# Destination ids spread by a matmul of ones in the second edge loop of a graph network

**Profiler page.** How to read it: one execution, slowest core, us unless ns; L and a number is a source line. 1 busy time by engine, 2 the same in 40 slices (tenths; PEclk the granted TensorE clock), 3 DMA queues, 4 the chain that set the end, 5 groups by cost and what they waited for, 6 DMA issues and landing times. The chain is left out here.

```text
span 9544.5 us, 209517 instructions
## 1 busy us (share of the span) xinstructions
PE 7741.5 (81%) x44836; PEld 6099.8 (64%) x45251; DVE 8045.5 (84%) x20383; ACT 6239.5 (65%) x18922; POOL 6378.6 (67%) x5685
## 2 busy tenths in 40 slices
PE   0838888888888888888888888498888888888845
PEld 0528888788788787887787787244555555555534
DVE  3559999999999999999999999455888888887844
ACT  2428888888888888888888888222555555555521
POOL 0477777777777777777777776432777777776756
PEclk9999999999999999999999999555889888988977
DMA  5324444444444444444444443211787777887753
GB/s 185 110 73 113 111 110 112 110 110 112 109 112 111 110 112 111 110 112 110 111 111 109 112 112 98 90 48 53 252 256 253 254 255 256 256 254 248 256 142 95
DMA packets 1028439, 1374.42 MB, mean 144 GB/s; under 512 B 258787, under 2 KB 714726, under 8 KB 1026342
## 3 DMA queue, kind: packets, MB, share of 16 engines
q0 software_dynamic: 268480, 460.88, 20.3%
q1 hardware_dynamic: 416998, 440.07, 15.7%
q10 hardware_dynamic: 342912, 472.92, 13.7%
HBM read 843.20 MB, written 529.96 MB: 144 GB/s over the span
## 5 line engine op out<-in xcount | busy, mean ns | idle before, releaser
L702 POOL DMA_INDIRECT feat<-src_table,e_pack x1664 | 2071.7, 1245 | 902.5 <-issue 458.1
L1578 POOL DMA_INDIRECT m_gs<-conv_table,m_pack x1664 | 1799.1, 1081 | 837.7 <-issue 594.4
L702 POOL DMA_INDIRECT feat_d<-dst_table,e_pack x1664 | 1835.2, 1103 | 507.1 <-issue 504.3
L1689 PE MATMUL bank<-m_mid,m_eq 128*128 128x384 f32 x3328 | 1401.5, 572 | 0.0
L1689 PEld LDWEIGHTS bank<-m_mid,m_eq 128*128 128x128 f32 x3328 | 696.9, 220 | 537.2 <-issue 283.4
L1028 PE MATMUL bank<-ident,stg 128*128 128x128 f32 (+1 forms) x4992 | 744.9, 308 | 279.6 <-DVE stg L742 279.6
L921 ACT ACTIVATE st<-bank 128x512 f32<-128x512 f32 (+1 forms) x1248 | 670.6, 592 | 439.7 <-PE bank L1028 346.5
L950 PE MATMUL bank<-ha,eq 128*128 128x164 f32 x3328 | 617.7, 332 | 347.7 <-issue 345.2
L1661 ACT ACTIVATE m_mid<-m_u,m_pack 128x64 f32<-128x64 f32 x1664 | 442.5, 336 | 698.2 <-DVE m_u L1619 654.9
L1652 ACT ACTIVATE m_orow<-bank 128x384 f32<-128x384 f32 x1664 | 716.8, 483 | 276.2 <-PE bank L1689 269.8
L1028 PEld LDWEIGHTS bank<-ident,stg 128*128 128x128 f32 (+1 forms) x4992 | 634.1, 154 | 383.5 <-DVE stg L742 379.6
(11 more groups left out here) (303 smaller groups left out, 21020.4 us busy)
## 6 DMA issues: line engine op xcount, KB each, us to landing
agg<-m_orow ACTq DMA_DIRECT2D x832, 384.0 KB
agg<-orow ACTq DMA_DIRECT2D x416, 336.0 KB
e_drow<-in_dst_flat SPq DMA_DIRECT2D x416, 256.0 KB
m_drow<-in_dst_flat SPq DMA_DIRECT2D x416, 256.0 KB
e_xs<-rbf_parts SPq DMA_DIRECT2D x832, 48.0 KB
m_xs<-rbf_parts SPq DMA_DIRECT2D x832, 48.0 KB
feat<-src_table,e_pack POOLq DMA_INDIRECT x1664
feat_d<-dst_table,e_pack POOLq DMA_INDIRECT x1664
```

The source lines that it names most:

```text
L702: pool.indirect_dma_start(out=out[:, j, 0:D], out_offset=None, in_=table, in_offset=bass.IndirectOffsetOnAxis(ap=idx[s][:, col + j:col + j ...
L1578: pool.indirect_dma_start(out=gs[s][:, j, :], out_offset=None, in_=conv_table, in_offset=bass.IndirectOffsetOnAxis(ap=idx[s][:, j:j + 1], ...
L1689: pe.matmul(banks[3 + j][:, 0:AGG1], eq[t.slot][:, j, :], mid_[t.slot][:, j, :], start=True, stop=True).then_inc(summed, 1)
```

**Old kernel.**

| what | before |
|---|---|
| time, median of 3 runs | 9512.44 us (9512.21 to 9519.04) |
| profiled execution's own time | 9546.32 us |
| its span in the profile | 9544.5 us |
| 7400 to 9000 us: groups passed | 267 |
| moved by DMA there | 405.69 MB, 254 GB/s |
| DMA queue 1 (SyncE's): share of 16 engines | 23.3% |
| DMA queue 10 (ScalarE's stores) | 33.5% |
| DMA queue 0 (gathers) | 22.5% |
| busy from 7400 to 8600, mean of 100 us: TensorE, VectorE, GpSimd | 86.95, 81.78, 72.48 us |
| granted TensorE clock in these stretches | 0.86 to 0.95 |
| second radial layer of a group (L1697, eight matmul records) | 1.56 us |

**Reference program.**

```python
src = src[_o]; dst = dst[_o]          # sorted by dst
...
h = silu(edge_scalars @ (Wfc1 / sqrt(16)))
w = h @ (Wfc2 / sqrt(64))
e0, e1 = f0[edge_src], f1[edge_src]
mid0 = w0 * e0 * sh0
mid1 = w3 * einsum('eum,em->eu', e1, sh1) / sqrt(3.0)
mid2 = w1[:, :, None] * e0[:, :, None] * sh1[:, None, :]
mid3 = w2[:, :, None] * e1 * sh0[:, :, None]
cnt = clip(segment_sum(ones, edge_dst), 1.0)
n_i = segment_sum(mid_i, edge_dst) / cnt
```

**Modification.** The destination ids are split once, in the preparation, into a multiple of 128 and a rest below 128, both exact in bf16, and stored in DRAM as two rows. In the second loop a load brings the two rows of 512 to two partitions, and a matmul with a 2x128 matrix of ones adds them and spreads the sum to all 128 partitions, into bank 7. VectorE compares from that bank. TensorE's order in a step was hidden layer, sums, second layer; it is now hidden layer, second layer, ones, sums.

```diff
+        dst_parts = dram("dst_parts", (2, EP), BF16)
...
                     hold(sp, stored, 48 * SB)
-                    hold(sp, made, 6)
+                    hold(sp, made, 8)
+                    for i in range(2):
+                        sp.dma_start(dst_parts[i].rearrange("(b t e) -> t b e", t=P, e=P), part_b[i][:, :, :])\
+                            .then_inc(dma_w, 16)
...
+                    for i, bits in enumerate((-P, P - 1)):
+                        ch.link(dve.tensor_scalar(part_i[i][:, :, :], dsts[:, :, 1:P + 1], bits, None, ALU.bitwise_and))
+                    ch.wait()
+                    for i in range(2):
+                        dve.tensor_copy(part_b[i][:, :, :], part_i[i][:, :, :]).then_inc(made, 1)
+                    ch.link(dve.memset(ones2[:, :], 1.0))
...
-        drow = [sb(f"drow{i}", [P, 512], I32) for i in range(4)]
+        drow = [sb(f"drow{i}", [2, 512], BF16) for i in range(4)]
...
-        drow_v = ins["dst_flat"].rearrange("(g n) -> g n", n=512)
+        drow_v = dst_parts.rearrange("s (g n) -> g s n", n=512)
...
-                        hold(sp, eq_made, n - 3)
+                        hold(sp, drow_mm, n - 3)
...
-                        sp.dma_start(drow[s][:, :], drow_v[at].broadcast_to([P, 512])).then_inc(big_in[s], 16)
+                        sp.dma_start(drow[s][:, :], drow_v[at].squeeze(0)).then_inc(big_in[s], 16)
...
-                        dve.wait_ge(big_in[s], m.loads(64))
+                        dve.wait_ge(drow_mm, m.n + 1)
                         need(dve, summed, 4 * (m.n - 3))
-                        dve.tensor_tensor(eq[s][:, :, :], drow[s][:, :].rearrange("p (t e) -> p t e", t=TG),
+                        dve.tensor_tensor(eq[s][:, :, :], banks[7][:, :].rearrange("p (t e) -> p t e", t=TG),
                                           rep(idx[s][:, 4:8], 2, P), ALU.is_equal).then_inc(eq_made, 1)
...
-                    if tail:
-                        t = g.back(3)
-                        pe.wait_ge(mids, t.n + 1)
-                        pe.wait_ge(scaled, t.n + 1)
-                        pe.wait_ge(eq_made, t.n + 1)
-                        for j in range(TG):
-                            need(pe, row_out, 4 * t.n - 3 + j)
-                            pe.matmul(banks[3 + j][:, 0:AGG1], eq[t.slot][:, j, :], mid_[t.slot][:, j, :],
-                                      start=True, stop=True).then_inc(summed, 1)
                     if mid:
...
                                            wt("Wfc2"), start=True, stop=True)
                             if j % 2:
                                 mm.then_inc(weights, 1)
+                    if front:
+                        need(pe, eq_made, n)
+                        pe.matmul(banks[7][:, :], ones2[:, :], drow[g.slot][:, :], start=True, stop=True)\
+                            .then_inc(drow_mm, 1)
+                    if tail:
+                        t = g.back(3)
+                        pe.wait_ge(mids, t.n + 1)
+                        pe.wait_ge(scaled, t.n + 1)
+                        pe.wait_ge(eq_made, t.n + 1)
+                        for j in range(TG):
+                            need(pe, row_out, 4 * t.n - 3 + j)
+                            pe.matmul(banks[3 + j][:, 0:AGG1], eq[t.slot][:, j, :], mid_[t.slot][:, j, :],
+                                      start=True, stop=True).then_inc(summed, 1)
```

More of the change, by code:

```diff
@@ L181, in build @@
         one = sb("one", [P, 1])
+        ones2 = sb("ones2", [2, P], BF16)
         rbf_w = sb("rbf_w", [P, 416], BF16)
@@ L208, in build @@
             cut = sb("cut", [P, SB, P + 1], F32, ph)
+            part_i = [sb(f"dst_part_i{i}", [P, SB, P], I32, ph) for i in range(2)]
+            part_b = [sb(f"dst_part_b{i}", [P, SB, P], BF16, ph) for i in range(2)]
             zrow = sb("zrow", [P, HALF1], F32, ph)
@@ L252, in _ @@
                         sp.dma_start(agg1[h][EP:EP + 1, :], zrow[0:1, :]).then_inc(dma_w, 16)
-                    hold(sp, dma_w, 128 + 16 * (H + 3))
+                    hold(sp, dma_w, 128 + 16 * (H + 5))
                 @block.gpsimd
@@ L611, in build @@
                     has_row, has_carry, node_a, NK)
-        edge_loop_1(nc, ctx, sem, banks, wt, rbf_w, ins, rbf_parts, conv_table, agg1, NG)
+        edge_loop_1(nc, ctx, sem, banks, wt, rbf_w, ones2, ins, rbf_parts, dst_parts, conv_table, agg1, NG)
         carry_add(nc, ctx, sem, banks, ident, ins, agg1, fix_idx, NT, chain)
@@ L1512, in _, with edge_loop_1 @@
                 batches(pe, NB, step)
-def edge_loop_1(nc, ctx, sem, banks, wt, rbf_w, ins, rbf_parts, conv_table, agg1, NG):
+def edge_loop_1(nc, ctx, sem, banks, wt, rbf_w, ones2, ins, rbf_parts, dst_parts, conv_table, agg1, NG):
     with ExitStack() as ph:
@@ L1538, in edge_loop_1 @@
         out_done = [sem(f"l1_out_done{i}") for i in range(2)]
-        (hid_mm, tanhed, hid_made, weights, mids, eq_made, summed, row_out, u_made, scaled) = (
-            sem("l1_" + n) for n in ("hid_mm", "tanhed", "hid_made", "weights", "mids", "eq_made", "summed",
+        (drow_mm, hid_mm, tanhed, hid_made, weights, mids, eq_made, summed, row_out, u_made, scaled) = (
+            sem("l1_" + n) for n in ("drow_mm", "hid_mm", "tanhed", "hid_made", "weights", "mids", "eq_made", "summed",
                                      "row_out", "u_made", "scaled"))
```

**Estimate beforehand.** With the transfer wait mostly gone, a two-group ring of 5.65 us a group, 5.75 with jitter, was to bound the second loop: 100 us less over 416 groups, some 8 us more preparation, giving 9420 us (range 9290 to 9520).

**Outcome.** Run time went down by 1.2%.

The changed kernel takes 9402.33 us (median of 4 runs, 9391.34 to 9411.02) beside 9515.74 us for the kernel before in the same session. The ratio is 0.988, 95% interval 0.9863 to 0.9897: 113 us, or 1.2%, faster.

What follows compares the result with a forecast made beforehand.

Steps and rivals of the forecast that it cites:

- Transfers hold TensorE up: Second edge loop: TensorE waits 1.05 us a group for transfers; moving 256 KB of 1.52 MB less removes most of it.
- The new order only costs: TensorE's order in the second loop: sums behind the second layer close a ring over two groups, so gain stays below 1.0 us.
- The ring over two groups: Second loop, sums through eviction, scaling, tanh, hidden layer, products, second layer, ones to sums: 11.3 us, or 5.65 a group.
- With jitter 5.75 us: Second loop: group time taken with jitter, above the ring's 5.65 us; 0.24 us times 416 groups is 100 us less.
- the 5.99 us for before: Second loop of the kernel before: 267 groups over 1600 us, 5.99 us each, about 2490 us for 416 groups.
- The 8 us for the preparation: Preparation: splitting the ids costs some 8 us, an estimate.
- The gathers as the next limit: GpSimd, second loop: four gathers take at least 5.4 us; if they alone set the pace at 5.45, about 9295 us.
- The way to slower: Granted clock stays 0.90: TensorE's 4.8 us in the ring stretch, group 6.1 us, about 9570 us; chance of slower overall 0.12.

**Why the prediction was right, and where it was not.**

The forecast was 9420 us (9290 to 9520) and faster with 0.80; measured were 9402.33 us. The cause of the gain, stated outright: before, the large loads of a group went out only when the products of four groups back were done, and they stood in a ring of three groups (issues 3.6 us, 4.6 us until the row had landed, hidden layer, sums, second layer, products: 17.3 us in one traced stretch, 17.7 us on average over the groups that waited for the row). The change shortens that ring twice, by a load of 2 KB in place of 256 KB and by moving the sums out of it. The kernel before with all its bytes and its old order, but with the large loads issued earlier, took 9390.67 us against 9524.09 us, and moved 271 GB/s: a gain of 133 us, beside the change's 113, without its means.

- *Transfers hold TensorE up, 1.05 us a group, and a load lighter by a sixth of the bytes takes most of it away.* The wait was the right one to look at: TensorE's matmul waited 209.7 us in 1600 us for the row before and not at all after. Its size was wrong, as the 71.3 us of the weight load are for the most part the same stalls seen a second time: the stall was 0.79 us a group. And the step read a late arrival as too many bytes, which is not what it was. With the same 256 KB load and only TensorE's new order the kernel took 9424.28 us and its transfers ran at 268 instead of 254 GB/s. The Trainium skill, "DMA: Bandwidth & Descriptors", section "Issuing engines are not separate DMA queues", says that DMAs of all issuing engines run on the same 16 engines and interleave. The trace agrees as far as it goes: three queues share them (33.5, 23.3 and 22.5% before), in sum 79%.
- *The new order only costs: it closes a ring over two groups.* This step failed by half. The order has two effects, and only one was in the sum. With the heavy load it gains 84 us by itself; with the light load it costs 41 us (9402.33 against 9360.89 us with the old order).
- *The ring over two groups, through TensorE's sums, ScalarE and VectorE: 11.3 us, 5.65 us each.* The changed kernel took 5.62 us. A second tanh of 0.59 us on ScalarE, busy for 62% of the time, cost 230 us, so the chain through ScalarE has next to no slack. It cost 0.56 us a group where half of 0.59 was expected; the longer sums at the lower clock would account for 0.16 of that, and about 0.1 is open. The length is right, and its shape (exactly two groups) is not shown: a kernel that moved ScalarE's scaling out of this ring took 9532.08 us, because that delayed the loads, and so tests nothing here.
- *With jitter 5.75 us.* Mis-sized by 0.13 us, 54 us in all. Why no jitter was left is not shown; the wait for the row and most of the low clock had gone. That the total still came within 18 us is luck: the 5.99 us for before came from an execution 34 us above the median, which hid most of the error. With the measured 5.62 us the same sum gives about 9366 us, 36 us too low. The gain itself was forecast as 92 us and measured as 113. The 8 us for the preparation, which no run had shown, were measured as 9.7.
- *The gathers as the next limit, 5.4 us.* With the old order and the spread the loop stops at 5.52 us, where GpSimd's four gathers and the gaps behind them take 5.5 us on average and GpSimd is hardly ever kept waiting; the bound held, 0.1 us higher than it was read.
- *The way to slower: the granted clock stays at 0.90.* It rose to 0.97, and the sums fell from 3.36 us a group (896.4 us for 267) to 3.04. Before, the clock followed the stalls: of the 158 sums behind a wait of the hidden layer of under 0.5 us all took 2.85 us, of the 74 behind a wait of 1.5 us or more 68 took 4.0 to 5.5 us (in one of them the granted clock was 0.50, which is 1.2 GHz). That is not all there is to it, since in the changed kernel 31 of 284 sums took 4.54 us with no such wait ahead of them.

**What to carry to other kernels.**

When an engine waits for a load, look at when the load was issued before counting its bytes: find what frees its slot, and follow the ring from there to the wait and back. Each load should wait only for the readers of its own tile; here the large ones waited for products and scaling that don't touch them, and moving three waits and one small load behind the large ones brought as much as a new matmul, a split table and a new order together. The Trainium skill, "Perfetto Trace Analysis", section "Optimization Strategy", advises to find the semaphore that ends a gap and make the dependency start sooner or complete faster; here both were to be had, and measured (9390.67 and 9360.89 us).

When two rows of waits name the same transfer, look whether they are one stall seen by two queues before adding them up.

Two changes that shorten the same ring need not add, and one of them may lengthen another: test each alone before keeping both.

**What the runs showed of the hardware.**

- The transfers were busy for 79% and moved 254 GB/s while TensorE waited for one of them, and moved 271 GB/s at 85% with the same loads issued earlier. Here a rate below 80% with a wait at the end of it was no saturation.
- Where TensorE waited for the row, it could go on 5.2 us after the last issue with 256 KB (120 groups of the kernel before) and 4.5 us with 2 KB (71 groups of the kernel with the spread and the old order). A load smaller by a factor of 128 gained 0.7 us.
- The clock adds its cost to that of a stall: the same eight records of the sums took 2.85 us at full clock and 4.0 to 5.5 us after long stalls, and the sums' mean fell from 572 to 525 ns a record once the wait for the row was gone. In the kernel before that was 0.5 us a group beside 0.79 us of stall.
- A matmul over 2 partitions with 512 columns of bf16 takes 0.38 us, as good as the 0.40 us over 128 partitions. VectorE's comparison takes the same 0.68 us from PSUM (fp32) and from SBUF (int32).
